# Token scores turned, a residual moved and the first expert step read by register, in a one-core MetaFormer block

## The chip, the core and the metric

The program runs on one core of one Trainium2 chip. The metric is the device time of one execution in microseconds. Every execution computes the whole block on the same inputs.

## What is computed

The input `x` is 8 images of 64 channels by 32x32 places (1024 tokens). The reference, cut to what matters here:

```python
x = x + conv_attention(ln_over_channels(x))        # 8 heads over channels, with biases
t = to_tokens(x)                                   # (8, 1024, 64)
h = ln(t)
logits = mean(h, axis=1) @ Wr + br                 # one row of 8 experts for each image
w = softmax(logits); scale = min(1, capacity / load); w = softmax(w * scale)
top_w, top_i = top_k(w, 2); top_w = softmax(top_w)
y = sum over the two: top_w * (gelu(h @ W1[top_i] + b1) @ W2[top_i] + b2)
t = t + ln(y + h) * gamma + beta
```

So all tokens of an image go to the same two experts, and those are known only when every token of the image has been normalised and its router scores have been averaged.

## The kernel before

The eight images stand as four pairs: one image on partitions 0 to 63 and one on 64 to 127, or, behind the attention, both halves of an image's tokens on the two halves of the partitions. Each engine has its own hand-written order of instructions, and waits on semaphores are the only thing between them; what stands behind a waiting instruction on an engine waits too.

The front of the program computes the channel attention and ends in `conv` (TensorE, L932), whose output VectorE adds to the input: `residual1` writes `T` (L620), one instruction for each image. `T` is then turned by TensorE, 128 tokens at a time (`turn_t`, L944), so that VectorE can take the token statistics (`turned_stats`, L626, into `bst2`). `scores` (L954) multiplies each block of 128 tokens with the router weights `wrbd`: `T` is the stationary operand, and the 16 columns of `wrbd` move. `centre_w2` (L1028) prepares the second expert weights. When all statistics are there, VectorE computes the reciprocal roots (`rstd2`, L633 to L549), weighs the scores with them (`weigh_scores`, L642), and TensorE spreads the roots over the partitions (`spread2`, L996) for `normal2` (L657), which writes the normalised tokens `UF`. `logits` adds the router's bias (L1008) and sums the weighted scores over tokens (L1011).

Then VectorE computes the routing (L649 to L774): softmax, capacity, second softmax, largest values, `indices` (a search for the place of the largest, two of eight first, then `top` is raised, six later), and the mix weights `wk` (L773, L774), for which ScalarE computes two tanh (L354, L359). ScalarE rounds `UF` to fp16 (`HI`, `round_hi`, L306), GpSimd computes the rest (`LO`, `low`, L442), and SP's queue copies both into one tile `ST` (L247), HI on partitions 0 to 63 and LO on 64 to 127.

The expert loop has eight steps, two for each pair (`step = 2 * pair + k`). In a step TensorE runs `up` (L1117) for both images of the pair with copied expert weights `w1g`, ScalarE the gelu (L378), and TensorE `down` (L1144) with `w2g`, one step later. Ahead of a pair's first `down` stands `residual3` (L1133), which reads `ST`. GpSimd copies `w1g` (L458) and `w2g` (L474) by expert numbers that it loads into registers (L453); the first one, for step 0 and the first image, is copied by ScalarE (L352). The gelu's bias is read by register for pair 0, and from `b1s` for the other pairs; VectorE computes `b1s` (L782 to L793) behind the last `normal2`. Behind a pair's second `down`, VectorE and ScalarE evacuate the output (L811, L391) and TensorE computes the moments of the last normalisation (`rows3`, L961; `columns3`, L967); a ladder of small steps leads from there to the output.

PSUM banks are shared: `normal2` of pair 2 reads the bank that `residual3` and `down` write, pair 3's `spread2` uses the banks of pair 1 again, and `keep_awake` (L1041) and `warm_up` (L1036) are matmuls whose results nobody reads.

Of the kernel before, what the change touches and what calls it, by code (L numbers as in the profile page):

```python
# [13 lines left out]
P = 128  # L14
# [8 lines left out]
TOP = 2  # L23
# [29 lines left out]
def build_program(nc, x_tok, x_cha, small, w12, consts, constb, out):  # L53
# [11 lines left out]
    with ExitStack() as ctx:  # L65
# [60 lines left out]
        wrbd = sb("wrbd", [P, 2 * E])  # L126
# [49 lines left out]
        rb = [[pB[:, 0:HALF], pB[:, HALF:N]], [pM[:, :], pS[:, :]], [pC[:, 0:HALF], pC[:, HALF:N]], [pM[:, :], pS[:, :]]]  # L176
# [4 lines left out]
        def pair_view(ap):  # L181
# [10 lines left out]
        ps_sc = pM  # L192
# [3 lines left out]
        ps_lg = [pS, pA[:, 0:HALF]]  # L196
# [11 lines left out]
                 "cbs conv t w1p w1h w1l w2p w2v pow1 tt bt sc red2 pow2 rb uf hi lo lgm lg lr rexp1 rexp2 "  # L208
                 "half_tanh rx1 rx2 rx3 wkd top w1g_first w1g "
# [51 lines left out]
        def _(act):  # L261
# [77 lines left out]
            evac_mt(1)  # L339
            act.wait_ge(s["w2p"], 1)  # L340
# [9 lines left out]
            act.wait_ge(s["w1h"], 2)  # L350
            act.wait_ge(s["w1l"], 2)
            nc.scalar.copy(w1g[:, 0, 0, 0, :, :], w1hl[:, bass.ds(first[0, 0], 1), :, :]).then_inc(s["w1g_first"], 1)  # L352
# [8 lines left out]
            def first_expert(k, b):  # L361
                if (k, b) not in first:
                    first[k, b] = nc.scalar.value_load(i8[0:1, b, k:k + 1], min_val=0, max_val=E - 1)
                return first[k, b]
# [61 lines left out]
        def _(pool):  # L426
# [69 lines left out]
            for k, b in ((0, 1), (1, 0), (1, 1)):  # L496
                experts[k][b] = load_expert(0, k, b)
                gather_w1(0, k, b, experts[k][b])
            experts[0][0] = load_expert(0, 0, 0)
# [25 lines left out]
        def _(dve):  # L525
# [111 lines left out]
            def weigh_scores(g):  # L637

                dve.wait_ge(s["sc"], NP)
                dve.wait_ge(s["pow2"], 1)  # L640
                cols = slice(2 * g * P, (2 * g + 2) * P)
                nc.vector.tensor_tensor(sw[:, cols].rearrange("p (k e) -> p k e", e=E),  # L642
                                        ps_sc[:, cols].rearrange("p (k e) -> p k e", e=E),
                                        r2[:, 2 * g:2 * g + 2, :].rearrange("p n k -> p (n k)").unsqueeze(2)
                                        .broadcast_to([P, 2 * G2, E]), ALU.mult).then_inc(s["lgm"], 1)
# [56 lines left out]
            turned_stats(0, 1)  # L702
            turned_stats(1, 0)
            residual1(2)
            turned_stats(1, 1)
            residual1(3)
# [60 lines left out]

            normal2(1, 1)
# [3 lines left out]
            dve.wait_ge(s["half_tanh"], 1)  # L772
            nc.vector.tensor_scalar(wk[:, :, 0], rsm[:, 7, :], -0.5, 0.5, ALU.mult, ALU.add)  # L773
            nc.vector.tensor_scalar(wk[:, :, 1], rsm[:, 7, :], 0.5, 0.5, ALU.mult, ALU.add).then_inc(s["wkd"], 1)  # L774

# [84 lines left out]
        def _(pe):  # L860
# [86 lines left out]
            def scores(p):  # L947

                pe.wait_ge(s["t"], 2 * p + 2)
                pe.wait_ge(s["wrd"], 2)  # L950
                if p == 0:
                    pe.wait_ge(s["w1f"], 1)
# [27 lines left out]
            def spread2(p, b):  # L980
                pe.wait_ge(s["pow2"], 1)
                if p == 0:
                    pe.wait_ge(s["w2v"], 1)
                    pe.wait_ge(s["cbs"], 2)
                    pe.wait_ge(s["mts"], 2)
                elif p == 1:
                    pe.wait_ge(s["lgm"], 2)
# [12 lines left out]
            def logits(g):  # L1000
                cols = slice(2 * g * P, (2 * g + 2) * P)
                pe.wait_ge(s["brz"], 1)
                if g == 0:
                    pe.wait_ge(s["cbs"], 1)
                    pe.wait_ge(s["mts"], 1)
                else:
                    pe.wait_ge(s["bt"], 2 * NP)
                mm(ps_lg[g][:, 0:2 * P], cf("ident"), brz[:, :], start=True, stop=False)  # L1008
                pe.wait_ge(s["lgm"], g + 1)
# [28 lines left out]
            def keep_awake(n):  # L1038

                for _ in range(n):  # L1040
                    mm(pA[:, HALF:N], wz[:, 0:P], wz[:, :], start=True, stop=True)  # L1041
# [36 lines left out]
            conv(2, 0)  # L1078
            turn_t(1, 0)
            conv(2, 1)  # L1080
# [3 lines left out]
            scores(0)  # L1084
            centre_w2()
            for p in range(2, NP):
                for b in range(2):
                    turn_t(p, b)
                scores(p - 1)
            scores(3)  # L1090
# [8 lines left out]
            pe.wait_ge(s["bt"], 2 * NP)  # L1099
            keep_awake(8)  # L1100

            def up(step):
                p, k = step // TOP, step % TOP
                for b in range(2):
                    if step == 0 and b == 0:
                        pe.wait_ge(s["w1g_first"], 1)
                    else:
# [159 lines left out]
```

## Time and profile before

| | |
|---|---|
| median of 3 runs | 123.42 us (121.7 to 123.75) |
| the profiled execution, whole time | 123.42 us |
| its span, first to last instruction | 121.6 us |
| mean granted clock of TensorE | 0.896 |
| busy: TensorE matmuls / loads | 105.8 us / 64.9 us |
| busy: VectorE / ScalarE / GpSimd | 71.0 / 46.6 / 32.6 us |
| the chain that ended last, by engine | PE 59%, DVE 18%, ACT 7%, issue 4%, DMA 3% |

The page gives busy time by engine, the span in 40 equal slices of 3.04 us, the chain of work that ended last, and the costliest groups of instructions. PE is TensorE, PEld its loading of stationary operands, DVE VectorE, ACT ScalarE, POOL GpSimd, SP the engine that issues most transfers; the granted clock is the share of TensorE's full clock that it was given. A group is named by its line, engine and operation, output<-input, and shapes. A busy TensorE need not work at its peak, since loads of the stationary operand and a lowered clock count as busy.

### The profile page before, as it was taken

The numbers are of one execution on the slowest core, as the hardware profiler recorded it, in microseconds if no ns is written. First come the engines' busy times: TensorE is split into PE (matmuls) and PEld (weight loads), VectorE is DVE, ScalarE is ACT, GpSimd is POOL, SyncE is SP. The second block draws the span as 40 slices with busy tenths as digits, with TensorE's granted clock in tenths as the row PEclk, the third lists the DMA queues.
The fourth block names the chain that finished last, engine by engine and source line by source line (L and its number), as shares of the span: only waits on it lengthen the run. The fifth ranks groups of instructions, "written<-read, shape, count | busy, mean of one in ns | idle before, by whom it ended". The sixth has DMA issues, their size and how long they took to land.

```text
span 121.6 us, 2297 instructions
## 1 busy us (share of the span) xinstructions
PE 105.8 (87%) x783; PEld 64.9 (53%) x785; DVE 71.0 (58%) x256; ACT 46.6 (38%) x79; POOL 32.6 (27%) x78
## 2 busy tenths in 40 slices
PE   5958989989998999999999988898999999998300
PEld 2436779973722999999878544223233333334100
DVE  0399998647876405290346889915416625659850
ACT  0007343554300010000026267999688589350000
POOL 5000030000300000000033164599827090194210
PEclk9999999999999855555579999999999999999965
DMA  3999970000000000000000510642800006007346
GB/s 69 348 421 370 342 259 5 0 0 0 5 0 0 0 0 0 5 0 0 0 0 5 132 46 0 157 104 62 199 3 0 0 0 164 13 7 165 86 98 161
DMA packets 6314, 9.82 MB, mean 81 GB/s; under 512 B 928, under 2 KB 3232, under 8 KB 6304
## 3 DMA queue, kind: packets, MB, share of 16 engines
q1 hardware_dynamic: 4784, 6.77, 20.5%
q10 hardware_dynamic: 1520, 2.92, 7.2%
q8 instruction: 6, 0.10, 0.3%
q14 instruction: 4, 0.03, 0.1%
HBM read 5.49 MB, written 2.10 MB: 62 GB/s over the span
## 4 chain that ended last, share of the span: by engine, by line
PE 59%; DVE 18%; ACT 7%; issue 4%; DMA 3%; POOLq 2%; POOL 1%; ACTq 1%; DVEq 0%
PE pM L954 10%; PE pC L1144 9%; PE pA L944 5%; PE pC L932 5%; DMA XT<-x_tok_dram 3%; PE pS L873 3%; PE pA L883 3%; PE pB L873 3%; PE pB L1028 3%; DVE bst L558 3%; PE pB L996 2%; PE pM L961 2%; ACT SQ L391 2%; PE pA L1117 2%; ACT U L278 2%
## 5 line engine op out<-in xcount | busy, mean ns | idle before, releaser
L442 POOL TENSOR_TENSOR LO<-UF,HI 128x512 f16<-128x512 f32 x8 | 9.1, 1155 | 32.5 <-ACT HI L306 32.3
L1144 PE MATMUL pC<-H,w2g 128*64 128x512 f32 x64 | 15.7, 602 | 0.0
L626 DVE BATCH_NORM_STATS2 bst<-pA 128x6 f32<-128x128 f32 x32 | 7.0, 285 | 10.5 <-PE pA L944 10.3
L954 PEld LDWEIGHTS pM<-wrbd,T 128*128 128x128 f32 x64 | 12.3, 298 | 0.8 <-issue 0.8
L954 PE MATMUL pM<-wrbd,T 128*128 128x16 f32 x64 | 12.2, 342 | 0.0
L306 ACT CAST HI<-UF 128x512 f16<-128x512 f32 x8 | 4.7, 617 | 18.8 <-DVE UF L657 18.8
L558 DVE BATCH_NORM_STATS2 bst<-XT 128x6 f32<-128x128 f32 x32 | 7.1, 282 | 5.0 <-DMA XT<-x_tok_dram 5.0
L228 POOL TENSOR_TENSOR XT<-XT,T 128x512 f32<-128x512 f32 x6 | 7.5, 1270 | 4.0 <-DVE XT L835 4.0
L811 DVE TENSOR_SCALAR U<-pC,c,wsm 128x512 f32<-128x512 f32 x8 | 6.2, 801 | 3.8 <-PE pC L1144 3.4
L448 POOL TENSOR_TENSOR w1hl<-SQ,w1hl 128x512 f16<-128x512 f32 x2 | 2.3, 1160 | 22.3 <-ACT SQ L301 22.3
L1036 PE MATMUL pM<-wz 128*128 128x512 bf16 x25 | 7.1, 444 | 1.3 <-POOL wz L435 1.3
L932 PE MATMUL pC<-U,MTs 64*64 64x512 f32 x32 | 7.2, 612 | 0.7 <-DVE T L620 0.7
L378 ACT ACTIVATE H<-pA,b1s 128x1024 f32<-128x1024 f32 x6 | 6.7, 1114 | 2.3 <-PE pA L1117 2.3
L458 POOL COPY w1g<-w1hl 128x256 f16 x15 | 5.5, 403 | 7.2 <-issue 4.5
L1144 PEld LDWEIGHTS pC<-H,w2g 128*64 128x64 f32 x64 | 4.0, 136 | 5.9 <-issue 5.2
L391 ACT ACTIVATE SQ<-pC,c 128x512 f32<-128x512 f32 x8 | 5.4, 689 | 3.8 <-PE pC L1144 3.0
L378 ACT ACTIVATE H<-pB,b1s 128x1024 f32<-128x1024 f32 x6 | 6.8, 1125 | 0.0
L835 DVE TENSOR_TENSOR XT<-U,pS 128x512 f32<-128x512 f32 x6 | 4.1, 684 | 4.3 <-PE pS L976 4.3
L944 PE MATMUL pA<-cst,T 128*128 128x128 f32 x32 | 6.5, 356 | 0.0
L620 DVE SCALAR_TENSOR_TENSOR T<-pC,cbs,X 128x512 f32<-128x512 f32 x8 | 5.6, 742 | 0.9 <-PE pC L932 0.9
L944 PEld LDWEIGHTS pA<-cst,T 128*128 128x128 f32 x32 | 5.0, 187 | 1.8 <-issue 0.8
L278 ACT COPY U<-pA 128x1024 f32<-128x1024 f32 x4 | 4.0, 1012 | 4.4 <-PE pA L883 4.4
(206 smaller groups left out, 192.3 us busy)
## 6 DMA issues: line engine op xcount, KB each, us to landing
out_dram<-XT SPq DMA_DIRECT2D x14, 128.0 KB, 2.5
XT<-x_tok_dram SPq DMA_DIRECT2D x2, 512.0 KB, 8.6
X<-x_cha_dram SPq DMA_DIRECT2D x8, 128.0 KB, 9.7
X<-x_cha_dram ACTq DMA_DIRECT2D x8, 128.0 KB, 10.2
ST<-HI SPq DMA_DIRECT2D x8, 128.0 KB, 2.4
ST<-LO SPq DMA_DIRECT2D x8, 128.0 KB, 2.4
XT<-x_tok_dram SPq DMA_DIRECT2D x2, 256.0 KB, 4.7
XT<-x_tok_dram ACTq DMA_DIRECT2D x2, 256.0 KB, 4.9
```

The lines of the kernel that those rows point to most:

```text
L228: engine.tensor_tensor(OUT[:, p, cols], V[:, p, cols], T[:, p, cols], ALU.add).then_inc(s_fin[2 * p + h], 1)
L378: nc.scalar.activation(H[:, step % 2, b, :], h_ps[b][:, :], ACT.Gelu, bias=bias, scale=1.0 / (S_U * S_W)).then_inc(s["gelu"], 1)
L391: nc.scalar.activation(SQ[:, p % 2, cols], y_ps[:, cols], ACT.Square, bias=c2[:, 2 * p + b:2 * p + b + 1]).then_inc(s["sq3"], 1)
L442: nc.gpsimd.tensor_tensor(LO[:, p, cols], UF[:, p, cols], HI[:, p, cols], ALU.subtract).then_inc(s["lo"], 1)
L558: return nc.vector.bn_stats(bst[:, p, j, :], XT[:, p, j * P:(j + 1) * P].rearrange("p (b c) -> p c b", b=2))
L626: last = nc.vector.bn_stats(bst2[:, p, j, :], tt[:, j * P:(j + 1) * P].rearrange("p (h c) -> p c h", h=2))
L873: last = mm(ps_g[g][:, l * G1:(l + 1) * G1], UT[:, p, j, 1:P + 1], UT[:, p, j, :], start=(j == 0), stop=(j == CH - 1))
L932: last = mm(half(cv[:, b * HALF:(b + 1) * HALF], h), half(MTs[:, p, :], b), half(U[:, p, h * HALF:(h + 1) * HALF], b), start=True, stop=True)
L944: last = nc.tensor.transpose(tt[:, j * P:(j + 1) * P], T[:, p, j * P:(j + 1) * P], cf("ident"))
L954: last = mm(ps_sc[:, p * P + j * 2 * E:p * P + (j + 1) * 2 * E], T[:, p, j * P:(j + 1) * P], wrbd[:, :], start=True, stop=True)
L1036: mm(pM[:, :], wz[:, 0:P], wz[:, :], start=True, stop=True)
L1144: last = mm(half(y_ps[:, b * HALF:(b + 1) * HALF], h), w2g[:, p % 2, b, k, :], H[:, step % 2, b, h * HALF:(h + 1) * HALF], start=False, st ...
```

## The change

Four things are changed.

1. `scores`: the router weights, widened with zeros to 32 columns, become the stationary operand, and `T` moves, 256 tokens for each of four matmuls, each writing 32 partitions of one bank. ScalarE copies the result to `SR` (`evac_scores`), and TensorE turns it back (`turn_scores`, two for each pair) into two other banks. `weigh_scores` reads those, one instruction for each pair. The bias part of the logits is a function of its own (`bias_logits`) and stands ahead of the first spread. Banks change places to make room.
2. `residual1` of pairs 2 and 3 moves up in VectorE's order, each ahead of one `turned_stats`; `conv(2,1)` moves up in TensorE's, and `centre_w2` behind the last scores.
3. The first `up` (`first_up`) reads the expert's weights in place, at an address from a register that TensorE loads itself, and takes its tokens from `ST`. ScalarE's copy of the first weights goes away, and GpSimd copies two instead of three for step 0. `up` and `down` take one image at a time, and wait for that image's gelu. Step 0 and step 1 are written out, and the spread of pair 3 stands behind `up` of step 2 instead of behind `up` of step 0.
4. The mix weights `wk` are computed ahead of `normal2`(1,1) and the six later index searches. On ScalarE the first exponential stands ahead of the rounding of the second image.

The core of the diff (the new `first_up`, `turn_scores` and `evac_scores` whole, the banks and names left out):

```diff
+            def evac_scores(p):
+                act.wait_ge(s["st"], p + 1)
+                if p >= 2:
+                    act.wait_ge(s["sc"], p - 1)
+                nc.scalar.copy(SR[:, p % 2, :], ps_st[:, 0:2 * P]).then_inc(s["sr"], 1)
...
-            round_hi(0, 1)
             act.wait_ge(s["rx1"], 1)
             nc.scalar.activation(rout[:, 2, :], rout[:, 1, :], ACT.Exp).then_inc(s["rexp1"], 1)
+            round_hi(0, 1)
...
-            act.wait_ge(s["top"], 1)
-            first = {(0, 0): nc.scalar.value_load(i8[0:1, 0, 0:1], min_val=0, max_val=E - 1)}
...
-            nc.scalar.copy(w1g[:, 0, 0, 0, :, :], w1hl[:, bass.ds(first[0, 0], 1), :, :]).then_inc(s["w1g_first"], 1)
...
+            dve.wait_ge(s["half_tanh"], 1)
+            nc.vector.tensor_scalar(wk[:, :, 0], rsm[:, 7, :], -0.5, 0.5, ALU.mult, ALU.add)
+            nc.vector.tensor_scalar(wk[:, :, 1], rsm[:, 7, :], 0.5, 0.5, ALU.mult, ALU.add).then_inc(s["wkd"], 1)
+
             normal2(1, 1)
...
-                for j in range(CH):
-                    last = mm(ps_sc[:, p * P + j * 2 * E:p * P + (j + 1) * 2 * E], T[:, p, j * P:(j + 1) * P], wrbd[:, :],
+                for q in range(4):
+                    chunks = T[:, p, :].rearrange("p (b q n) -> p q b n", b=2, q=4)[:, q]
+                    last = mm(ps_st[32 * q:32 * (q + 1), 0:2 * P].rearrange("p (b n) -> p b n", b=2), wrbd[:, :], chunks,
                               start=True, stop=True)
+                last.then_inc(s["st"], 1)
+
+            def turn_scores(p):
+                pe.wait_ge(s["sr"], p + 1)
...
+                for b in range(2):
+                    at = (p % 2 * 2 + b) * P
+                    last = nc.tensor.transpose(ps_sc[p // 2][:, at:at + P], SR[:, p % 2, b * P:(b + 1) * P], cf("ident"))
                 last.then_inc(s["sc"], 1)
...
+            def first_up(b):
+
+                pe.wait_ge(s["top"], 1)
+                expert = nc.tensor.value_load(i8[0:1, b, 0:1], min_val=0, max_val=E - 1)
+                if b == 0:
+                    pe.wait_ge(s_st[0], 64)
+                for a in range(2):
+                    for h in range(2):
+                        cols = slice(h * HALF, (h + 1) * HALF)
+                        last = mm(h_ps[b][:, cols], w1hl[:, bass.ds(expert, 1), a, :], ST[:, b, cols],
+                                  start=(a == 0), stop=(a == 1))
+                last.then_inc(s["mm1"], 1)
...
+            for b in range(2):
+                first_up(b)
+            up(1, 0)
+            residual3(0)
+            down(0, 0)
+            up(1, 1)
+            down(0, 1)
+
+            for step in range(2, TOP * NP + 4):
...
-                if step == 0:
+                if step == TOP:
                     for b in range(2):
                         spread2(3, b)
```

Where rows move. TensorE's queue from the last convolutions to the first spread, before; `L932` is `conv`, `L944` `turn_t`, `L954` `scores`, `L1028` `centre_w2`, `L996` `spread2`:

```order
L932 MATMUL pC<-U,MTs 64x512 x2
L944 MATMUL pA<-cst,T 128x128 x4
L932 MATMUL pC<-U,MTs 64x512 x4
L944 MATMUL pA<-cst,T 128x128 x4
L932 MATMUL pC<-U,MTs 64x512 x2
L954 MATMUL pM<-wrbd,T 128x16 x8
L1028 MATMUL pB<-cst,w_sb 128x64 x8
L944 MATMUL pA<-cst,T 128x128 x8
L954 MATMUL pM<-wrbd,T 128x16 x8
L944 MATMUL pA<-cst,T 128x128 x8
L954 MATMUL pM<-wrbd,T 128x16 x16
L996 MATMUL pB<-cst,r 64x128 x8
```

The same place of TensorE's queue in the changed kernel, from pair 1's last convolution-side turn on; `L938` is `conv`, `L950` `turn_t`, `L964` `scores`, `L974` `turn_scores`, `L1047` `centre_w2`, `L1024` `bias_logits`:

```order
L938 MATMUL pC<-U,MTs 64x512 x2
L974 MATMUL pS<-cst,SR 128x128 x2
L964 MATMUL pM<-T,wrbd 32x256 x4
L950 MATMUL pA<-cst,T 128x128 x8
L974 MATMUL pS<-cst,SR 128x128 x2
L964 MATMUL pM<-T,wrbd 32x256 x4
L950 MATMUL pA<-cst,T 128x128 x8
L974 MATMUL pB<-cst,SR 128x128 x2
L964 MATMUL pM<-T,wrbd 32x256 x4
L1047 MATMUL pB<-cst,w_sb 128x64 x8
L974 MATMUL pB<-cst,SR 128x128 x2
L1024 MATMUL pM<-brz,cst 128x256
```

The scores became four wide matmuls for each pair with two turns behind them, the preparation of W2 went behind the last scores, and the bias matmuls of the logits went ahead of the spread.

TensorE's queue at the start of the expert loop, before: `up` of step 0 (`L1117`, banks `pA` and `pB`), the spread of pair 3 (`L996`), `up` of step 1, `residual3` (`L1133`), `down` of step 0 (`L1144`):

```order
L1117 MATMUL pA<-HI,w1g 128x512 x4
L1117 MATMUL pA<-LO,w1g 128x512 x2
L1117 MATMUL pB<-HI,w1g 128x512 x4
L1117 MATMUL pB<-LO,w1g 128x512 x2
L996 MATMUL pM<-cst,r 64x128 x8
L996 MATMUL pS<-cst,r 64x128 x8
L1117 MATMUL pA<-HI,w1g 128x512 x4
L1117 MATMUL pA<-LO,w1g 128x512 x2
L1117 MATMUL pB<-HI,w1g 128x512 x4
L1117 MATMUL pB<-LO,w1g 128x512 x2
L1133 MATMUL pC<-ST,cstb 64x512 x4
L1144 MATMUL pC<-H,w2g 64x512 x4
```

The same queue in the changed kernel from `residual3` of pair 0 on, behind `first_up` and the first image's `up` of step 1; `L1153` is `up`, `L1169` `residual3`, `L1177` `down`, `L1014` `spread2`:

```order
L1169 MATMUL pC<-ST,cstb 64x512 x4
L1177 MATMUL pC<-H,w2g 64x512 x2
L1153 MATMUL pB<-HI,w1g 128x512 x4
L1153 MATMUL pB<-LO,w1g 128x512 x2
L1177 MATMUL pC<-H,w2g 64x512 x2
L1153 MATMUL pA<-HI,w1g 128x512 x4
L1153 MATMUL pA<-LO,w1g 128x512 x2
L1153 MATMUL pB<-HI,w1g 128x512 x4
L1153 MATMUL pB<-LO,w1g 128x512 x2
L1014 MATMUL pS<-cst,r 64x128 x8
L1014 MATMUL pM<-cst,r 64x128 x8
L1177 MATMUL pC<-H,w2g 64x512 x4
```

The spread of pair 3 went from behind `up` of step 0 to behind `up` of step 2, with `residual3`, both `down` of step 0 and both `up` of step 2 ahead of it.

## Rows read from the trace of the kernel before

**Rows 1.** The page's slices of the span: TensorE's granted clock, in tenths.

```profile
PEclk9999999999999855555579999999999999999965
```

**Rows 2.** Chain of work that ended last: start us, us, engine, output, line, instructions.

```profile
33.60 1.00 PE pC L932 x4
34.60 0.60 PE pA L944 x4
...
39.59 1.89 PE pM L954 x16
41.48 3.45 PE pB L1028 x16
44.93 1.90 PE pA L944 x8
...
51.84 6.64 PE pM L954 x32
58.48 1.91 PE pB L996 x16
60.38 1.15 PE pS L1008 x2
...
62.30 0.43 PE pA L1008 x2
...
63.16 1.05 PE pB L996 x16
64.24 0.70 DVE UF L657
```

**Rows 3.** Timeline, 44 to 80 us: start, us, engine, line, operation [idle before <-releaser].

```profile
44.97 0.59 ACT L341 COPY w2c<-pB 128x512 f32<-128x512 f32 x1 [11.64 <-PE pB L1028]
...
52.80 0.20 DVE L633 TENSOR_SCALAR v<-bst 128x64 f32<-128x64 f32 x1
...
54.57 0.23 DVE L549 SCALAR_TENSOR_TENSOR r<-nwt 128x64 f32<-128x64 f32 x1
...
67.94 1.27 SPq L247 DMA_DIRECT2D ST<-LO  x2
...
72.81 0.21 ACT L359 ACTIVATE rsm<-rsm 128x8 f32<-128x8 f32 x1 [0.42 <-DVE rsm L765]
...
74.26 1.27 DVE L657 TENSOR_TENSOR UF<-T,pC 128x512 f32<-128x512 f32 x2
...
77.71 0.34 DVE L793 TENSOR_REDUCE b1s<-hb 128x8 f32<-128x64 f32 x2
...
79.62 1.11 ACT L378 ACTIVATE H<-pA,b1s 128x1024 f32<-128x1024 f32 x1
```

**Rows 4.** The chain again: moment rows (L961) and columns (L967) of the first pair.

```profile
83.98 0.64 PE pM L961 x8
...
86.03 0.37 PE pM L967 x2
```

**Rows 5.** Busy time (and instructions) by stretch of TensorE to GpSimd, then clock, DMA.

```profile
31.20:34.60 3.40, 3.40 (x35) 1.98 (x33) 3.08 (x11) 0.53 (x2) 1.03 (x1) 1.00 0.02 5
...
38.05:41.45 3.40, 3.40 (x25) 2.39 (x25) 2.20 (x6) 0.00 (x0) 0.00 (x0) 1.00 0.00 0
```

**Rows 6.** The page's transfers: output<-input, queue, KB each, us to landing.

```profile
ST<-LO SPq DMA_DIRECT2D x8, 128.0 KB, 2.4
```

**Rows 7.** The chain once more: index searches, residual, down and up of the loop.

```profile
73.38 0.82 DVE i L743 x7
...
84.62 0.55 PE pC L1133 x4
85.17 0.86 PE pC L1144 x4
...
87.41 0.75 PE pA L1117 x6
88.16 0.65 PE pB L1117 x6
```

More of the change, by code:

```diff
@@ L339, in _ @@
             evac_mt(1)
+            for p in range(NP):
+                evac_scores(p)
             act.wait_ge(s["w2p"], 1)
@@ L1008, in logits @@
                 mm(ps_lg[g][:, 0:2 * P], cf("ident"), brz[:, :], start=True, stop=False)
+            def logits(g):
+                cols = slice(2 * g * P, (2 * g + 2) * P)
                 pe.wait_ge(s["lgm"], g + 1)
@@ L1078, in _ @@
             conv(2, 0)
+            conv(2, 1)
             turn_t(1, 0)
-            conv(2, 1)
+            scores(0)
             conv(3, 0)
@@ L1083, in _ @@
             conv(3, 1)
-            scores(0)
-            centre_w2()
[L1086 to L1090, printed above, removed]
+            turn_scores(0)
+            scores(1)
+            turn_t(2, 0)
+            turn_t(2, 1)
+            turn_scores(1)
+            scores(2)
+            turn_t(3, 0)
+            turn_t(3, 1)
+            turn_scores(2)
+            scores(3)
+            centre_w2()
+            turn_scores(3)
+            bias_logits(0)
+            bias_logits(1)
             spread2(0, 0)
@@ new lines, in up @@
+            def up(step, b):
+                p, k = step // TOP, step % TOP
+                pe.wait_ge(s["w1g"], 2 * step + b - 1)
+                pe.wait_ge(s["gelu"], 2 * (step - 1) + b + 1)
+                for n, (a, src, done) in enumerate(((0, HI, s["hi"]), (1, HI, s["hi"]), (0, LO, s["lo"]))):
+                    if k == 0 and n != 1:
+                        pe.wait_ge(done, 2 * p + b + 1)
+                    for h in range(2):
+                        last = mm(h_ps[b][:, h * HALF:(h + 1) * HALF],
+                                  w1g[h * C:(h + 1) * C, p % 2, k, b, a, :],
+                                  src[h * C:(h + 1) * C, p, b * HALF:(b + 1) * HALF],
+                                  start=(n == 0), stop=(n == 2))
+                last.then_inc(s["mm1"], 1)
@@ L1134, in residual3, with down @@
                            ST[:, 2 * p + b, h * HALF:(h + 1) * HALF], start=True, stop=False)
-            def down(step, between=None):
+            def down(step, b):
                 p, k = step // TOP, step % TOP
-                if k == 0:
-                    residual3(p)
-                pe.wait_ge(s["gelu"], 2 * (step + 1))
-                pe.wait_ge(s["g2"], 2 * (step + 1))
-                for b in range(2):
-                    for h in range(2):
-                        last = mm(half(y_ps[:, b * HALF:(b + 1) * HALF], h), w2g[:, p % 2, b, k, :],
-                                  H[:, step % 2, b, h * HALF:(h + 1) * HALF],
-                                  start=False, stop=(k == TOP - 1))
-                    if b == 0 and between:
-                        between()
-                last.then_inc(s["mm2"], 1)
+                pe.wait_ge(s["gelu"], 2 * step + b + 1)
+                pe.wait_ge(s["g2"], 2 * step + b + 1)
+                for h in range(2):
+                    last = mm(half(y_ps[:, b * HALF:(b + 1) * HALF], h), w2g[:, p % 2, b, k, :],
+                              H[:, step % 2, b, h * HALF:(h + 1) * HALF],
+                              start=False, stop=(k == TOP - 1))
+                if b == 1:
+                    last.then_inc(s["mm2"], 1)
             def keep_awake_at_end(n):
@@ L1183, in _ @@
                     rows3(q + 1)
-                def between():
-                    if step > TOP * NP and odd and q + 1 < NP:
-                        columns3(q + 1)
-                    if odd and q >= 0:
-                        spread3(q, 1)
-                    if step < TOP * NP and odd and q + 1 >= 0:
-                        columns3(q + 1)
-                if 1 <= step <= TOP * NP:
-                    down(step - 1, between)
-                else:
-                    between()
+                if step <= TOP * NP:
+                    if step % TOP == 1:
+                        residual3(step // TOP)
+                    down(step - 1, 0)
+                if step > TOP * NP and odd and q + 1 < NP:
+                    columns3(q + 1)
+                if odd and q >= 0:
+                    spread3(q, 1)
+                if step < TOP * NP and odd and q + 1 >= 0:
+                    columns3(q + 1)
+                if step <= TOP * NP:
+                    down(step - 1, 1)
                 if not odd and 0 <= (step - 4) // TOP < NP:
```

99 lines of the change are left out of this document (41 added, 58 removed).

## Prediction

> **What bounds the kernel now.** I read the page's slices first, then the chain of work that ended last, then the timeline around its slow places. The profiled execution lasts 123.42 us, the median of the runs shown: a span of 121.6 and 1.8 around it, which I take as unchanged. Up to about 41.5 us TensorE's granted clock is full; then it stands at half for six slices [rows 1]. In that stretch the chain lies on TensorE without a break: scores, centring of W2, turns, scores. Pair 0's 16 score instructions take 1.89 us at the full clock, the last 32 take 6.64 at half, and four turns that took 0.60 become 0.95 (8 in 1.90) [rows 2]. A score instruction moves 16 columns behind a load of 128, so loading sets its price. VectorE has its statistics at 52.8 and its rsqrt at 54.80 [rows 3], and the first spread of that result can start only at 58.48 [rows 2]: TensorE's queue is late, by 3.7 us even against statistics that it held up itself.
>
> From 64.24, the second `normal2` of pair 0 [rows 2], the limit is a ladder of short steps across engines: routing on VectorE, expert copies, the first two steps of the expert loop. From the gelu of step 2 at 79.62 [rows 3] on, the pairs run at a steady pace. So I sum three stretches: to that `normal2`, from there to that gelu, and the rest.
>
> **First stretch: scores turned, residual moved.** Removed: 64 score instructions, 1.89 + 3.3 (half of the last 32) + 6.64, near 11.8 us. Added, per pair: four matmuls of 32 output columns with 256 moving ones, the shape of the moment rows, 0.64 at the full clock; two turns of the kind of the moment columns, 0.37 [rows 4]; and a ScalarE copy of 128x256, half of W2's copy of 0.59, in ScalarE's idle 11.64 us [rows 3], for which nothing waits, since a conv or four turns lie between a pair's scores and its turning back. The two bias matmuls of the logits, 0.43 each, move ahead of the first spread [rows 2].
>
> I go through TensorE's new order at the full clock. conv(2,0) starts at 33.6; with conv(2,1) and pair 2's residual drawn forward nothing waits, so convs at 1.00, turns at 0.60 [rows 2] and scores at 0.64 bring it through conv(3,1) at 39.4 (33.6 + 4 x 1.0 + 2 x 0.6 + 0.64). Then turn_scores 0.37, scores(1) 0.64, four turns 0.6: 41.0. The next turn waits for the half before's statistics, which now stand behind pair 3's residual, to about 41.2: 0.2 lost, the price of that move. Then 0.6 + 0.37 + 0.64 + 1.2 + 0.37 + 0.64, centring W2, turn 0.37, biases 0.86, spread 1.05. Centring is 16 loads of 128 columns like scores(0)'s, so 1.9 in place of 3.45 [rows 2]. Sum 8.0: the first spread ends at 49.2 in place of 60.39. VectorE's statistics end at 45.4, its rsqrt 2.0 later at 47.4 [rows 3], inside that. Behind the spread stood 3.85 us to the `normal2`, with 1.15 + 0.43 of bias in them [rows 2]; without the biases 2.3 are left: 51.5 in place of 64.24, **a gain of 12.7**. `weigh_scores` is now four instructions, each half the size; they run beside the spread.
>
> With the clock at half it is less. If it falls at 41.5 as before, the list costs 0.95 + 0.5 + 1.3 + 1.9 + 0.5 + 1.3 + 3.45 + 0.5 + 1.7 + 1.9, in all 14: the spread ends at 55.2, and the gain is 7. If it falls only at 45, ahead of centring, about 10. So the term lies between 7 and 12.7, by the clock alone.
>
> Which? In 38.05 to 41.45, after which it fell, TensorE was busy throughout: one conv, some turns, and the 16-column scores. In 31.20 to 34.60, also busy throughout, stood turns, 64-column matmuls and one conv, and the clock held [rows 5]. The new stretch is turns, with a pair's 256-column scores (0.64) after every eight or so: more turns than the first had, and long operands where that had short ones. I take "holds", barely.
>
> **Second stretch: first up by register, mix weights first.** Three things change here, and they don't add.
> First up drops ScalarE's copy but reads `ST`, so it waits for pair 0's four transfers. The LO pair was issued from 67.94, the second at 68.6 [rows 3]; with 2.4 to landing [rows 6]: 71.0. The register loads lie under that wait. Then 4 matmuls, 0.86 (each taken as a quarter of the down step's 0.86 [rows 7]), and gelu 1.11 [rows 3]: 73.0.
> VectorE now waits for the half tanh ahead of its index searches, and that tanh stands on ScalarE behind this gelu. Tanh 0.21 [rows 3], two operations on `wk` of that size: 73.5. Behind that wait are queued `normal2`(1,1) 0.64, six searches 0.82 [rows 7], `normal2`(2,*) 1.27 [rows 3]: 76.2, in place of 75.5. `wk` itself comes 0.9 earlier, but the first down waits for `normal2`(2,*), which free its bank, so that gives nothing.
> Third, and this speaks against the change: the spread of pair 3 leaves step 0, where it lay in idle time, for behind up of step 2. VectorE's `normal2`(3,*) wait for it; behind them in VectorE's queue stands the whole calculation of `b1s`, and the gelu of step 2 waits for that. TensorE from 76.3: residual 0.55, down 0.86, up 0.65, down 0.86, up 0.75 + 0.65 [rows 7], spread 2 x 1.05 [rows 2]: 6.4, so 82.8. `normal2`(3,1) 0.7; then to `b1s` 1.25 (before: four `normal2` from 74.26 end at 76.8, the sums at 78.05 [rows 3]): 84.8. That gelu stood at 79.62: **a loss of 5.2**. Bounds: 4.2 if the transfers land a microsecond sooner, 6 if the register loads show. POOL's gathers (about 78) are no longer on this path. For the finer waits of `down` I count nothing: in the steady steps both gelus are done by then.
>
> **The rest.** The order of steps from 3 on is as before, so the shift stays. But the new ladder has holes: TensorE has one up (0.75) between 72.6 and 76.3, and waits again, twice, before the moment rows of pair 0. At the end, behind its last work, the clock fell [rows 1]. A fall behind the first hole puts about 3 us of dense work at half price: **a loss of 1.5**; bounds 0 and 3.2 (both holes).
>
> **Sum.** 121.6 - 12.7 + 5.2 + 1.5 = 115.6; with 1.8, **117.4 us**; I say 117.5.
>
> **Rivals.**
> 1. *The clock falls among the turns.* Seven gained at 41.5, ten at 45, middle 8.5: 121.6 - 8.5 + 5.2 + 1.5 + 1.8 = 121.6 (120.1 to 123.3 with the holes at 0 or 3.2). For it: the fall after 41.45 came with TensorE wholly busy, so being busy isn't enough. Against it: 31.20 to 34.60 [rows 5]. The Trainium skill, "TensorE: Matmul & The Clock Gate", Part 4 (PE-mode transpose), says that transposes don't count as activity for the clock as other matmuls do; by that rule this rival would be the forecast, and the trace leaves it open. Chance 35%.
> 2. *The late spread costs nothing*, because VectorE reaches `normal2`(3,*) late anyway: 121.6 - 12.7 + 1.5 + 1.8 = 112.2. Against it: `normal2`(2,*) end at 76.2, 6.6 us ahead of the spread's new end. Chance 8%.
> 3. *Slower: half clock through the second stretch.* If the clock, once down in the turns, comes back only behind the moment rows, the 6.4 of TensorE's serial list and the ups and downs around it, 9.5 in all, cost twice: 121.6 - 7 + 5.2 + 9.5 + 1.8 = 131.1. It decides (over 2% slower) from 4.3 us of such extra on. Against it: the same spreads and logits brought the clock back last time (a spread of 1.91, the next 1.05 [rows 2]). Chance 8%.
>
> **Numbers.** My case 45%, rival 1 35%, rival 2 8%, rival 3 8%, the rest unnamed. Range: from 114.5 (my case without a hole and with the transfers sooner is 114.9) to 123.5 (rival 1's end); rivals 2 and 3 stay outside. Two per cent, about what a measurement here can tell, is 2.5 us: faster means under 121. That is my case, rival 2 and a quarter of rival 1, 62%; within 2% most of rival 1, 28%; slower 10%.
>
> **What would show it.** Granted clock at full from 38 to 50, first spread ending near 49, second `normal2` near 51.5: the first term. First up starting when `ST` lands and not at the indices, VectorE idle ahead of `wk`, and the gelu of step 2 released by `b1s` some 20 us behind that `normal2` (15.4 before): the second. Clock at half somewhere behind first up: the third. I am wrong if the clock is half among the turns, or if POOL or the indices still release step 2.

## The result

The changed kernel takes **115.29 us** (median of 10 runs, 113.54 to 116.97) against 123.4 of the kernel before in the same call: a ratio of 0.932, 95% interval 0.923 to 0.941. Its profiled execution takes 115.17 us, of which the span is 113.4 (121.6 before); mean granted clock 0.956; TensorE 93.8 us busy with matmuls and 49.5 with loads, VectorE 70.9, ScalarE 47.9, GpSimd 32.2.

The page's slices of the changed kernel, to be held against [rows 1]: six slices at half, with one at 0.8 and one at 0.7 beside them, became one at half and one at 0.8, and they lie elsewhere. Both kernels fall again at their end.

```profile
PEclk9999999999999999999999589999999999999855
```

Its chain of work that ended last, from the convolutions of pair 2 to the gelu of step 2 (start us, us, engine, output, line, instructions):

```profile
33.48 1.02 PE pC L938 x8
...
35.09 0.57 PE pM L964 x8
...
37.25 1.03 PE pC L938 x4
...
40.00 0.63 PE pA L950 x4
40.63 0.22 PE pS L974 x2
...
43.23 1.93 PE pB L1047 x16
...
46.38 1.05 PE pB L1014 x16
...
49.22 0.89 DVE rout L732
50.11 0.61 DVE UF L663
...
53.42 2.37 DMA ST<-LO
...
55.92 1.03 PE pA L1141 x4
...
58.11 0.21 ACT rsm L363
...
61.24 0.62 PE pC L1169 x4
...
62.93 1.39 PE pB L1153 x5
64.32 1.76 PE pC L1177 x4
...
67.48 1.02 PE pS L1014 x16
68.50 0.90 PE pM L1014 x16
```

The stretch that took TensorE from 39.59 to 60.39 before is over at 47.43, since scores are now 0.57 for a pair and the clock is full. The timeline gives the two ends of the ladder, in the same kernel: the second `normal2` at 50.03 (64.24 in [rows 2]), and the gelu of step 2 at 71.35 (79.62 in [rows 3]).

```profile
50.03 0.68 DVE L663 TENSOR_TENSOR UF<-T,pA 128x512 f32<-128x512 f32 x1
...
68.55 0.69 DVE L663 TENSOR_TENSOR UF<-T,pS 128x512 f32<-128x512 f32 x1 [7.36 <-PE pS L1014]
...
71.35 1.11 ACT L381 ACTIVATE H<-pA,b1s 128x1024 f32<-128x1024 f32 x1 [3.70 <-DVE b1s L799]
```

So the first end came 14.2 us earlier and the second only 8.3: the ladder between them grew from 15.4 to 21.3 us. In it VectorE stands idle for 7.36 us ahead of pair 3's `normal2`, waiting for the spread that the change put behind `up` of step 2, and ScalarE 3.70 for `b1s` behind that. From that gelu to the moment rows of pair 0 it is 4.36 us in both kernels (79.62 to 83.98, 71.35 to 75.71), and the rest keeps its shift. The sum is 14.2 - 5.9 = 8.3, and the span fell by 8.2.

Busy time by stretch of the changed kernel (TensorE, its loads, VectorE, ScalarE, GpSimd; then clock, DMA share, GB/s):

```profile
38.00:45.00 7.00, 6.78 (x64) 4.65 (x62) 6.01 (x26) 1.12 (x3) 0.00 (x0) 1.00 0.01 2
...
58.10:61.20 3.10, 0.82 (x6) 0.25 (x6) 2.84 (x17) 2.84 (x5) 2.20 (x5) 1.00 0.02 5
...
62.40:65.80 3.40, 3.40 (x12) 0.57 (x10) 0.00 (x0) 1.34 (x2) 2.43 (x8) 0.50 0.35 83
```

The clock holds through the turns. Ahead of the end of the span it falls once, at 62.4, right behind the hole of 58.1 to 61.2 in which TensorE had 0.82 us of work. The twelve executions of the changed kernel lie in three groups: three took 113.5 to 113.9 us (mean clock 0.981 to 0.984), five 115.0 to 115.3 (0.956 to 0.970), four 116.5 to 117.0 (0.950 to 0.971). The profiled one, which has the fall, is of the second group. I take the first group to be without it, as the profiled execution of `turns_only` below is (113.40 us, 0.984), so a fall costs about 1.5; only one execution of the changed kernel has a trace, and what lengthens the third group isn't shown.

### The profile page after: what moved, and what is told of

Its sections match the earlier page's. It is cut to its first block, busy times and chain, and to the rows that moved or that the text cites. A ratio compares the mean times of both kernels' runs of the same rounds, so it can differ in the third digit from the quotient of the medians.

```text
span 113.4 us, 2260 instructions
## 1 busy us (share of the span) xinstructions
PE 93.8 (83%) x753; PEld 49.5 (44%) x755; DVE 70.9 (62%) x258; ACT 47.9 (42%) x82; POOL 32.2 (28%) x77
## 4 chain that ended last, share of the span: by engine, by line
PE 57%; DVE 19%; ACT 6%; DMA 6%; issue 5%; SPq 2%; DVEq 1%; ACTq 0%
PE pC L1177 12%; PE pC L938 5%; DMA XT<-x_tok_dram 4%; PE pS L879 4%; PE pA L950 4%; PE pA L889 3%; PE pB L879 3%; PE pB L1153 3%; DVE bst L562 3%; DVE UF L663 3%; ACT SQ L394 2%; PE pM L980 2%; DMA ST<-LO 2%; PE pC L1169 2%; PE pA L1153 2%
## 5 line engine op out<-in xcount | busy, mean ns | idle before, releaser
L1177 PE MATMUL pC<-H,w2g 128*64 128x512 f32 x64 | 16.8, 633 | 0.0
L1177 PEld LDWEIGHTS pC<-H,w2g 128*64 128x64 f32 x64 | 4.1, 140 | 5.8 <-issue 4.9
L938 PE MATMUL pC<-U,MTs 64*64 64x512 f32 x32 | 6.1, 613 | 0.0
L663 DVE TENSOR_TENSOR UF<-T,pS 128x512 f32<-128x512 f32 x2 | 1.4, 683 | 7.4 <-PE pS L1014 7.4
L1153 PE MATMUL pA<-HI,w1g 64*128 64x512 f16 x28 | 4.2, 380 | 1.9 <-ACT H L381 1.9
L308 ACT COPY SR<-pM 128x256 f32<-128x256 f32 x4 | 1.5, 372 | 9.0 <-PE pM L964 9.0
L950 PE MATMUL pA<-cst,T 128*128 128x128 f32 x32 | 5.0, 284 | 0.2 <-DVE bst L630 0.2
```

The costliest lines, as they stand in the source:

```text
L938: last = mm(half(cv[:, b * HALF:(b + 1) * HALF], h), half(MTs[:, p, :], b), half(U[:, p, h * HALF:(h + 1) * HALF], b), start=True, stop=True)
L950: last = nc.tensor.transpose(tt[:, j * P:(j + 1) * P], T[:, p, j * P:(j + 1) * P], cf("ident"))
L1153: last = mm(h_ps[b][:, h * HALF:(h + 1) * HALF], w1g[h * C:(h + 1) * C, p % 2, k, b, a, :], src[h * C:(h + 1) * C, p, b * HALF:(b + 1) * H ...
L1177: last = mm(half(y_ps[:, b * HALF:(b + 1) * HALF], h), w2g[:, p % 2, b, k, :], H[:, step % 2, b, h * HALF:(h + 1) * HALF], start=False, st ...
```

## The experiments

**The two halves apart.** `front_alone` is the changed kernel up to the normalisation of pair 0, with the expert loop, copies and mix weights of the kernel before; `back_alone` is the reverse. Cut to what decides:

```diff
# front_alone, against the changed kernel
-            for b in range(2):
-                first_up(b)
...
+                if step == 0:
+                    for b in range(2):
+                        spread2(3, b)
...
+            nc.scalar.copy(w1g[:, 0, 0, 0, :, :], w1hl[:, bass.ds(first[0, 0], 1), :, :]).then_inc(s["w1g_first"], 1)
# back_alone, against the changed kernel
-            for p in range(NP):
-                evac_scores(p)
...
+            residual1(2)
...
+            residual1(3)
```

> The change's first part alone: scores turned, residuals, bias, convolutions and centring moved; everything behind pair 0's normalisation as in the kernel before (first weights copied, spread of pair 3 behind up of step 0, mix weights behind the searches). Theory: the front gains 14.2 us by itself and the new second half loses, so this kernel is faster than the whole change: second normal2 at 50.1, from there to the gelu of step 2 15.4 to 16.5 as before, 109 to 110.5 us in all. Rival: the second half of before can't use the earlier start (GpSimd's gathers and VectorE's routing do not come 14 us earlier), 113 us or more, no better than the change.

> The second half alone: scores, residuals and convolutions as in the kernel before; first up by register, mix weights first, spread of pair 3 behind up of step 2. Theory: second normal2 at 64.2 as before and the gelu of step 2 some 20 to 21.3 us behind it instead of 15.4, 128 to 129.3 us in all, slower than before by 4 to 5 per cent. Rival: the loss of the second half arises only because the front is early (the half clock behind the first hole, transfers still under way), 123.4 to 125.

`front_alone` takes **109.58 us** (109.45 to 109.84), 0.897 of before, interval 0.891 to 0.903: 5.7 us less than the median of the whole change, and 4.0 less than its fastest execution. Its timeline:

```profile
49.96 0.67 DVE L668 TENSOR_TENSOR UF<-T,pA 128x512 f32<-128x512 f32 x1
...
65.80 1.11 ACT L387 ACTIVATE H<-pA,b1s 128x1024 f32<-128x1024 f32 x1
```

`back_alone` took 127.17 us in its profiled execution (mean clock 0.918) and 129.65 to 129.88 in three others (0.881 to 0.891), against 122.26 of before in that call. None of them lies in the 128 to 129.3 expected; all are above the rival's 123.4 to 125. I compare the ladder in its one trace, that of the 127.17. Its chain:

```profile
62.53 0.70 DVE UF L652
...
64.62 1.70 SPq L247
...
69.52 1.05 PE pA L1109 x4
...
74.84 0.62 PE pC L1137 x4
...
79.49 1.02 PE pM L991 x16
...
83.10 0.23 DVE b1s L788
```

| kernel | second `normal2` | gelu of step 2 | between |
|---|---|---|---|
| before | 64.24 | 79.62 | 15.4 |
| first part alone | 49.96 | 65.80 | 15.8 |
| second part alone | 62.53 | 83.35 | 20.8 |
| whole change | 50.03 | 71.35 | 21.3 |

The halves add in their sum: the first part moves the start by 14.2 and leaves the ladder almost alone, the second makes the ladder some 5.4 longer from either start. Both rivals fall: the old second half can use the early start, and the loss doesn't need it.

That the two 5.4 are equal is a coincidence. From the residual to the gelu `back_alone` takes 8.51 us with the clock at 1.00, and the whole change 10.11 with its fall. Ahead of the residual `back_alone` takes 12.3 and the whole change 11.2: SP's queue spent 1.70 us on one of the HI transfers, 0.61 in the changed kernel, so first up started 7.0 behind `normal2` instead of 5.9.

`back_alone` starts 1.7 earlier than the kernel before, mostly because its clock fell later in that execution: 1.93 for `centre_w2` where [rows 2] have 3.45. 5.4 less 1.7 is 3.7, and its profiled execution is 3.75 longer than the 123.42. The kernel before has shorter executions too: in that call, four took 121.7 to 122.3 us (mean clock 0.907 to 0.910) and three 123.4 to 123.8 (0.894 to 0.901). If the shorter ones are those in which the clock fell later, which no trace shows, the first part gains 14.2 on the others and about 12.5 on these.

**The spread of pair 3.** Taken out of the whole change (`spread_early`), and added alone to the first part (`front_spread_late`):

```diff
# spread_early, against the changed kernel
             up(1, 0)
+            for b in range(2):
+                spread2(3, b)
             residual3(0)
...
-                if step == TOP:
-                    for b in range(2):
-                        spread2(3, b)
# front_spread_late, against front_alone
-                if step == 0:
+                if step == TOP:
                     for b in range(2):
                         spread2(3, b)
```

> The changed kernel with one thing put elsewhere: the spread of pair 3 stands directly behind the first image's up of step 1, in TensorE's hole ahead of the residual, and not behind up of step 2. Theory (the spread's place gates step 2): the last two normal2 follow those of pair 2 at once, b1s is ready near 63.8 us of the span, and the gelu of step 2 starts when ScalarE is through its rounding and beta, near 67, in place of 71.35. About 4.3 us off 115.3: 111. The hole being filled, the clock may also stay full. Rival (the late spread costs nothing, step 2 is gated elsewhere): 114 to 115.5.

> The first part alone (109.58 us), with one step of the second half added: the spread of pair 3 goes from behind up of step 0 to behind up of step 2. Theory: the spread then ends near 68.3, normal2 of pair 3 near 69.0, b1s near 70.3, and the gelu of step 2 starts at 70.4 instead of 65.8: 114 to 114.5 us, which is nearly all that the second half loses. Rival: the loss comes from the mix weights and the wait for the transfers, and the late spread alone costs 1 to 2: 110.6 to 111.6.

`spread_early` takes 110.56 us (110.5 to 112.72), 0.896 of before (0.890 to 0.902). Its chain no longer has spread or `b1s`; the gelu of step 2 waits for ScalarE's own queue, at 66.75. In this execution, with the spread in the hole, the clock stayed at 1.00 from 58 to 70.

```profile
65.97 0.14 ACT T L317
...
66.75 2.10 ACT H L381 x2
```

`front_spread_late` takes 114.27 (114.01 to 114.88), 0.929 (0.914 to 0.945), with this row in its timeline:

```profile
71.09 1.11 ACT L387 ACTIVATE H<-pA,b1s 128x1024 f32<-128x1024 f32 x1 [5.56 <-DVE b1s L804]
```

One moved spread is 4.7 us either way, nearly all that the second half loses. The fall of the clock is part of it: the profiled execution of `front_spread_late` has it too (0.50 from 62 to 64 us), and held against the changed kernel's executions of 113.5 to 113.9 us, `spread_early` saves only 3.1. The rest of the second half, with the spread early, is 110.56 - 109.58 = 1.0.

**The mix weights.** `weights_late` puts the three lines of `wk` back behind the index searches, and `early_and_late` does that and the early spread.

```diff
-            dve.wait_ge(s["half_tanh"], 1)
-            nc.vector.tensor_scalar(wk[:, :, 0], rsm[:, 7, :], -0.5, 0.5, ALU.mult, ALU.add)
-            nc.vector.tensor_scalar(wk[:, :, 1], rsm[:, 7, :], 0.5, 0.5, ALU.mult, ALU.add).then_inc(s["wkd"], 1)
-
             normal2(1, 1)
```

> The changed kernel with the mix weights put back behind the six later index searches. Theory (weights first makes VectorE wait 1.8 us for the half tanh and delays the normal2 that free the bank of the first residual): VectorE goes on with normal2 and searches from 56.6 us, the residual starts about 1.3 us earlier, 114. Rival (weights first is a gain, because the mixed second weights come earlier): the first down waits for them, 116.3.

> The changed kernel with both cures: the spread of pair 3 right behind the first up of step 1, and the mix weights behind the six index searches. Theory: the spread was worth 4.7 us; the mix weights' place then still holds residual and down of step 0 back by 1.4 us (59.87 instead of 61.28), of which GpSimd's weights of step 2 (ready at 63.4) and ScalarE's queue leave about 1: the gelu of step 2 at 65.5 to 66, 109.3 to 110 us. Rival: the two gains are one and the same hole, so nothing is added to 110.6.

`weights_late` takes 112.84 (112.56 to 113.84), 0.917 (0.911 to 0.923), 2.4 under the change. In the changed kernel VectorE idled 1.77 us ahead of `wk`; here the searches fill that gap, and the residual starts at 59.87 instead of 61.24:

```profile
58.38 0.17 DVE L779 TENSOR_SCALAR wk<-rsm 128x8 f32<-128x8 f32 x1 [0.39 <-ACT rsm L363]
...
59.87 0.62 PE L1169 MATMUL pC<-ST,cstb 128*64 128x512 f16 x4 [0.64 <-DVE UF L663]
...
68.76 1.11 ACT L381 ACTIVATE H<-pA,b1s 128x1024 f32<-128x1024 f32 x1 [3.33 <-DVE b1s L799]
```

Expected were 114 and the residual's part alone. In this execution the clock stayed full as well (1.00 from 54 to 84 us). Held against the changed kernel's executions of 113.5 to 113.9 us, the gain is about 0.9, and the gelu of step 2 stands 18.7 behind the second `normal2` (50.06), where `turns_only` below, which has no fall either, has 19.7. So the place of the mix weights is worth 1.4 at the residual and about 1 in all; the rest of the 2.4 I put down to the clock. But `early_and_late` takes 110.44 (110.11 to 111.85), 0.903 (0.895 to 0.910): next to `spread_early`'s 110.56 it adds next to nothing, which is the rival's time and not the theory's 109.3 to 110. Why isn't shown. Its one trace is of its longest execution, the 111.85, in which the transfers of `ST` landed late (3.93 us, where `spread_early` has 2.38), so first up started at 57.63 and the half tanh, which the reordering was to get out of the way, came at 59.82.

**The clock behind the hole.** `fill_hole` adds eight idle matmuls behind `up` of step 1 for the first image; `turns_only` asks whether turns hold the clock, by putting four turns of `T` in the place of the score matmuls of pairs 1 to 3.

```diff
# fill_hole, against the changed kernel
             up(1, 0)
+            pe.wait_ge(s["uf"], 3)
+            for _ in range(8):
+                mm(pS[:, :], wz[:, 0:P], wz[:, :], start=True, stop=True)
# turns_only, against the changed kernel
-                for q in range(4):
+                for q in range(4 if p else 0):
+                    last = nc.tensor.transpose(ps_st[:, q % 2 * P:(q % 2 + 1) * P], T[:, p, q * P:(q + 1) * P], cf("ident"))
+                for q in range(0 if p else 4):
```

> The changed kernel with eight idle matmuls of 512 columns (results read by nobody) in TensorE's hole ahead of the first residual, and nothing else. Theory (the fall of the clock at 62.4 us came from that hole and cost its half of the work behind it): granted clock full from 56 to 68, the step-2 gelu about 1.4 us earlier, 113.9. Rival (the fall lies beside a wait and costs nothing, or comes anyway): 115.3.

> The changed kernel, with the four score matmuls of pairs 1 to 3 replaced by four turns of blocks of T into the same bank, so TensorE runs almost nothing but turns from 38 to 45 us (this leaves out the router scores of those pairs, so the mix it computes is another). If turns do not hold the clock, it falls between 40 and 48 us, the first spread ends 2 to 4 us later and the time is 117.5 to 121. If they hold it, the clock stays full there, four turns cost 0.6 like the four score matmuls, and the time is 115 to 115.6.

`fill_hole` takes 114.43 (113.57 to 116.08), 0.925 (0.917 to 0.934), inconclusive: the median lies between the two expectations, two of the four executions took 113.6 as the shortest of the changed kernel do, and the trace is of the longest. The transfers that first up waits for took 3.84 us there instead of 2.37, the hole lay ahead of first up, and the clock was half from before 60 on, so the fill itself ran at half:

```profile
53.73 3.84 DMA ST<-LO
...
57.71 1.03 PE pA L1141 x4
58.74 1.53 PE pB L1141 x4
...
61.66 2.16 PE pS L1208 x8
```

`turns_only`, which leaves out the router scores of pairs 1 to 3, takes 113.43 (113.34 to 114.93), 0.931 (0.922 to 0.940), less than either expectation. Its windows, where from 38 to 45 us TensorE runs little but turns and the centring:

```profile
40.00:44.00 4.00, 3.96 (x33) 3.63 (x34) 3.67 (x19) 0.74 (x2) 0.00 (x0) 1.00 0.00 0
44.00:48.00 4.00, 4.00 (x35) 3.20 (x34) 2.96 (x12) 0.60 (x2) 0.00 (x0) 1.00 0.01 4
...
58.00:60.00 2.00, 0.82 (x6) 0.26 (x6) 1.83 (x16) 1.96 (x5) 1.31 (x5) 1.00 0.00 0
...
62.00:64.00 2.00, 2.00 (x14) 0.41 (x10) 0.00 (x0) 0.56 (x1) 1.25 (x4) 1.00 0.68 162
```

Turns hold the clock here, so the first rival's cause is gone. Nor did it fall behind the hole in this execution, so the row is also the second half without a fall: its gelu of step 2 stands at 69.57, 19.7 behind its second `normal2` at 49.83. Of the 1.8 us between its profiled execution and the changed kernel's, that is 1.6.

**The first up by register.** `copy_first` puts ScalarE's copy of the first weights back, and takes first up's tokens from `HI` and `LO`, without the wait for `ST`.

```diff
+            nc.scalar.copy(w1g[:, 0, 0, 0, :, :], w1hl[:, bass.ds(first[0, 0], 1), :, :]).then_inc(s["w1g_first"], 1)
...
-                        last = mm(h_ps[b][:, cols], w1hl[:, bass.ds(expert, 1), a, :], ST[:, b, cols],
-                                  start=(a == 0), stop=(a == 1))
```

> The changed kernel with the register read of the first up undone: ScalarE copies the first expert's weights again and GpSimd the second image's, and the first up takes HI and LO, not ST; the rest stays. Theory (the register read waits for ST, 1.0 us longer than the copies took, but is bounded on the other side by the half tanh): about 0.5 to 1 us faster, 114.5. Rival (the register read is a gain): 116 or more.

It takes 115.61 (115.21 to 116.93), 0.940 (0.932 to 0.948), between the theory's 114.5 and the rival's 116: no gain and no loss that these runs can tell. Its profiled execution has the fall of the clock (0.50 from 62 to 64 us), so it stands beside the changed kernel's 115.0 to 115.3. Its copy ended at 55.3 and first up no longer waits for a transfer, but the copy holds back the tanh behind it on ScalarE, a VectorE step fell beside GpSimd's work, and the half tanh came at 58.39 against 58.11:

```profile
54.90 0.40 ACT w1g L361
...
56.84 1.09 DVE rsm L774
...
58.39 0.22 ACT rsm L368
```

**Inside the first part.** Two orders undone in `front_alone`, one at a time:

```diff
# front_conv_apart
             conv(2, 0)
-            conv(2, 1)
             turn_t(1, 0)
+            conv(2, 1)
# front_residual_back
-            residual1(2)
             turned_stats(1, 0)
-            residual1(3)
+            residual1(2)
             turned_stats(1, 1)
+            residual1(3)
```

> The first part alone (109.58 us), with the four turns of pair 1 put between the two convolutions of pair 2. Theory: two convolutions side by side, which write the two row halves of one bank, took 1.02 us for both; apart they take 1.0 each, so TensorE is 1.0 us later from there on, the second normal2 comes near 51.0 instead of 50.03, 110.4 to 110.6 us in all. Rival: they overlap only because TensorE waited there for something else, and nothing changes: 109.4 to 109.8.

> The first part alone (109.58 us), with VectorE's residual additions of pairs 2 and 3 each back behind one token-statistics block, as in the kernel before. Theory: the turns of pair 2 and conv(3,*) come later by up to one statistics block (0.8 us), TensorE idles and the second normal2 is 0.5 to 1.2 us later, 110.1 to 110.8 us. Rival: what the residuals lose the statistics win, since the first turn then waits less for the half before; nothing changes: 109.4 to 109.8.

`front_conv_apart` takes 110.68 us (110.61 to 110.85), 1.1 more than the first part alone and just above what was expected; its second `normal2` stands at 51.00. (By the code the two convolutions read the two halves of the partitions and write a bank each; the expectation has that wrong.) Its chain has two convolutions of four instructions where the changed kernel has eight in 1.02:

```profile
33.46 1.00 PE pC L943 x4
...
35.05 1.00 PE pC L943 x4
```

`front_residual_back` takes 110.96 (110.47 to 113.62), 1.4 more, where 0.5 to 1.2 was expected; its second `normal2` stands at 51.34. TensorE waits for the residual, which now stands behind a block of statistics:

```profile
35.58 0.68 DVE bst L635 x3
36.25 0.66 DVE T L629
...
37.05 1.08 PE pC L943 x4
```

**A further version.** `front_plus` is `front_alone` with the half tanh behind the second gelu of step 0, the second half of pair 3's spread behind `up` of step 1, and two of GpSimd's copies earlier.

```diff
-                if step == 0:
-                    half_tanh()
                 gelu(p, k, 1)
+                if step == 0:
+                    half_tanh()
...
-                if step == 0:
-                    for b in range(2):
-                        spread2(3, b)
+                if step <= 1:
+                    spread2(3, step)
```

> The first part alone (109.58 us) with three steps moved in the ladder behind it: ScalarE's half tanh behind the second gelu of step 0 (up of step 1 then starts near 59.6 instead of 60.74), the second half of pair 3's spread behind up of step 1, and GpSimd's first two weight copies of pair 1 ahead of its second LO block (64.4 to 63.3). Theory: the gelu of step 2 waits for those copies and for ScalarE's queue, and comes 0.6 to 1.0 us earlier, 108.6 to 109.0 us. Rival: GpSimd's LO block or VectorE's mix weights, now 0.5 us later, take the place of what was removed: 109.4 to 110.

It takes 109.47 (109.2 to 109.53): the same as `front_alone`. `up` of step 1 did start earlier, at 59.05 instead of 60.74, but GpSimd's copies came at 64.21 where they had come at 64.37, and `up` of step 2 still waits for them: the rival.

## Why the prediction came out as it did

**The first term, 12.7: right in kind, too small.** It measured 14.2, against the profiled execution of the kernel before. The working goes wrong at two of its steps. "33.6 + 4 x 1.0 + 2 x 0.6 + 0.64" puts the end of conv(3,1) at 39.4; it came at 38.28, because conv(2,0) and conv(2,1), now side by side, took 1.02 together. The front's list therefore needed three units of 1.0, not four, and `front_conv_apart` gives the 1.0 back. The kernel before had the pattern further up in its chain, where both convolutions of pair 0 stand in one row of eight; I read only the rows of the pair that moved.

```profile
27.64 1.17 PE pC L932 x8
```

One of the two convolutions reads partitions 0 to 63, the other 64 to 127. The Trainium skill, "TensorE: Matmul & The Clock Gate", Part 3 (packing small matmuls), says that small matmuls on different row groups of the array run at the same time; these rows agree with it. The other step is the list behind: from the turn at 40.00 to the end of the spread it took 7.4 us where I summed 8.0, mostly turns of scores at 0.22 instead of 0.37, eight turns at 1.03 instead of 1.2, and scores at 0.57 instead of 0.64. Against that, the 2.3 behind the spread were 2.6.

The draw-forward of the residuals, which I priced at a loss of 0.2 and no gain of its own, is worth 1.4 (`front_residual_back`): without it, conv(3,0) waits for a residual that stands behind statistics. My list assumed that gain when it let nothing wait.

**The clock among the turns.** I took "holds, barely", and it held with room: `turns_only` held it too. Rival 1 is out, and with it, for this kernel, the rule on transposes that I had put beside it from Part 4 (PE-mode transpose) of the same page of the Trainium skill; the windows above show the clock at 1.00 where TensorE runs turns. What precedes the fall in the kernel before and in `back_alone` is what both share and the changed kernel lacks there: 16 score instructions of 16 columns (1.89 us). The centring of W2 stands near in all three: in the kernel before the clock fell as it began (3.45 us), in `back_alone` behind it (1.93), and in the changed kernel it ran at 43.23 with the clock full (1.93). So the centring alone doesn't bring the clock down; that the narrow scores do is likely, and no run moves them alone.

**The second term, a loss of 5.2: right in its cause, too large at the wait for `ST`.** Every part of the ladder is in the chain above: first up waiting for `ST`, VectorE waiting for the half tanh, the spread behind `up` of step 2, `b1s`, the gelu. Without a fall of the clock the whole ladder took 19.7 us (`turns_only`), against 15.4: a loss of 4.4 (19.74 less 15.38). The working's own steps add up to 5.05, not 5.2. The step that I had too long is the landing of the transfers. I took SP's times from the kernel before, where the two HI transfers, which stand ahead of the LO pair, kept its queue for 2.29 us; in the changed kernel it was 1.34:

```profile
65.60 2.29 SPq L247 DMA_DIRECT2D ST<-HI  x2
...
51.38 1.34 SPq L248 DMA_DIRECT2D ST<-HI  x2
```

So first up started 5.9 behind `normal2`, not 6.8, though it took 1.03 for each image and not the 0.86 that I had taken from `down`. This is the case for which I had given the bound of 4.2, transfers a microsecond sooner. From the residual to the gelu I had 8.5, and without the fall 8.51 came. Rival 2, that the late spread costs nothing, is out by `front_spread_late`: it is the larger part of the loss. What I didn't price by itself is the place of the mix weights: I set `normal2`(2,*) 0.7 later than in the kernel before, and against `weights_late` the place costs 1.4 at the residual and about 1 at the gelu.

**The third term, 1.5 for a fall behind the first hole: there, but not in every execution.** The fall is where I put it (62.4 to 65.8 at 0.50), and the two groups of executions that I take to be with and without it lie some 1.5 apart. I had it as certain in my sum, and its absence only as a bound. Rival 3, half clock through the whole second stretch, didn't happen, neither here nor in `back_alone`.

**The sum.** 12.7 - 5.2 - 1.5 = 6.0 was forecast, 14.2 - 4.4 - 1.5 = 8.3 came: 117.5 against 115.3. Two thirds of the miss are the first term, one third the second, both the same way, so no error hid another.

## What to carry to other kernels

When a change moves a short step out of a gap in one engine's queue to free the steps behind it, look through the queue of the engine that consumes it: here 2 us of spread, moved past four steps, held VectorE's next instruction and all that stood behind it, and gave back a third of a 14 us gain, the fall of the clock behind the empty place included. Where a change has an early and a late half, price and test them crosswise; here the early half alone (109.58 us) beats the whole (115.29). And before pricing two equal instructions at twice one, look in the trace for a place where they already stand side by side.

## What the runs showed of the hardware

A VectorE step of 128x64 with two inputs, which took 0.23 us in the kernel before with GpSimd idle, took 0.89 beside GpSimd's `LO`, and ended about when that did. The kernel before, then the changed one:

```profile
63.92 0.23 DVE L726 TENSOR_TENSOR rout<-rout,rsm 128x64 f32<-128x64 f32 x1
...
48.87 1.15 POOL L445 TENSOR_TENSOR LO<-UF,HI 128x512 f16<-128x512 f32 x1 [16.75 <-ACT HI L313]
...
49.22 0.89 DVE L732 TENSOR_TENSOR rout<-rout,rsm 128x64 f32<-128x64 f32 x1
```

A step of 128x8 elements did the same in `copy_first` (the 1.09 above, beside an `LO` from 56.74), where it takes 0.17 in `early_and_late` with GpSimd free. The Trainium skill, "SBUF — State Buffer", Summary (rules for kernel authors), says that when VectorE is in its two-port mode, or has two SBUF inputs while GpSimd's operation reads SBUF, the second to issue is blocked until the first ends. The rows of the 128x64 step agree with it; the 128x8 step has one tensor input, and no run shows the mode in which it ran. The 0.66 us that the first step lost more than cover the 0.3 us by which the way from the first spread to the second `normal2` came out longer than I had it.

The time of the transfers of `ST` varies from one trace to another, and with the issuing code unchanged it is SP's queue that takes longer. In the traces of `fill_hole` and `early_and_late` one LO transfer kept it for 1.88 and 2.00 us, where 0.61 is usual, and the chain has 3.84 and 3.93 us to the landing instead of 2.37; in the kernel before and in `back_alone` it was one of the HI pair, 1.56 and 1.70. The executions traced for `fill_hole` and `early_and_late` are the longest of their kernels, and what holds the queue isn't shown. First up, which the change made wait for these transfers, takes that on as scatter.
